# Expert layer 1 on four 64x64 tiles, router sums over image pairs on DVE, context by one-pass transposes, bias on two row strips

### What does this kernel compute?

```python
t = _to_tokens(x)                                    # (16, 256, 64)
t = t + _L1_attn_ref(_ln_t(t), fc_w, fc_b, score_w)  # causal over the 16 images
t = t + _L1_ffn_ref(_ln_t(t), Wr, br, W1, b1, g1, be1, m1, v1, W2, b2, g2, be2, m2, v2, Wo, bo)

def _L1_ffn_ref(x, Wr, br, W1, b1, ...):
    feat = jnp.mean(x, axis=0)                       # mean over the 16 images
    w = jax.nn.softmax(feat @ Wr + br, axis=-1)      # (256, 8), one weight for each pixel and expert
    h = jnp.einsum('bfd,edh->bfeh', x, W1) + b1
    h = jax.nn.relu(_bn(h, g1, be1, m1, v1))
    h = jnp.einsum('bfeh,ehk->bfek', h, W2) + b2
    h = jax.nn.relu(_bn(h, g2, be2, m2, v2))
    y = jnp.einsum('bfeh,ehd->bfed', h, Wo) + bo
    return jnp.einsum('bfed,fe->bfd', y, w)
```

### What was edited?

Layer 1 used two tiles of 64 rows and 128 columns for a duo; now it uses four of 64x64. The router's logits used sixteen matmuls, one for each pair of images; now DVE adds the four pairs of a block first (new stage `xr`) and four matmuls remain. The context went to channels by 32 ordinary matmuls with the identity, of 64 columns each; now by 16 transposes of 128 columns, which wait for the scan step by step. The expert bias went in by two matmuls for each of the four output banks, each over 16 rows and 64 columns; now, for each pixel half, by two matmuls of 32 rows and 128 columns on different row strips, one for each block. For this the router's weights are written twice, 32 columns apart, and the row parameters are loaded twice. ORDER is another list: among other things both blocks' first statistics come ahead of the first normalisation, the first `mix` comes two layer-1 stages earlier, and `t2.3` comes before `mix.4` instead of behind `mix.19`. The counts of `warm` (16) and `heat` (40) are the same.

```diff
-        row_par = sb("row_par", [Q * E, n_rows])
+        row_par = sb("row_par", [NK * STRIP, n_rows])      # STRIP = 32
...
-            sp.dma_start(row_par[:], row_params).then_inc(rows_loaded, 16)
+            sp.dma_start(row_par[0:STRIP], row_params).then_inc(rows_loaded, 16)
+            sp.dma_start(row_par[STRIP:2 * STRIP], row_params).then_inc(rows_loaded, 16)
...
+            def sum_pairs(n):
+                dve.wait_ge(xs_ready, n + 1)
+                x, two = xs[:, n // Q, n % Q], tile(f"xtwo{n}", P, 2, P)
+                V.tensor_tensor(two, x[:, 0:2, :], x[:, 2:4, :], ALU.add).then_inc(pairs_added, 1)
+                dve.wait_ge(pairs_added, n + 1)
+                V.tensor_tensor(tile(f"xsum{n // Q}{n % Q}", P, P), two[:, 0, :], two[:, 1, :], ALU.add).then_inc(xsum_ready, 1)
...
-                V.tensor_tensor(tile("wsoft", P, Q, E), ex, each(sm, P, Q, E), ALU.mult).then_inc(wt_ready, 1)
+                soft = tile("wsoft", P, NK * STRIP)
+                for s in range(NK):
+                    V.tensor_tensor(soft[:, s * STRIP:s * STRIP + Q * E].rearrange("p (q e) -> p q e", q=Q), ex,
+                                    each(sm, P, Q, E), ALU.mult).then_inc(wt_ready, 1)
...
             def context_out(n):
-                pe.wait_ge(ctx_ready, context_at(k, q, BK - 1))
                 for i in range(PK):
-                    for h in range(2):
-                        T.matmul(bank[OUT[k][q]][h * C:(h + 1) * C, i * P:(i + 1) * P], ctxs[:, k, q, 2 * i + h, :], w("ident"),
-                                 start=(i == 0), stop=False)
+                    pe.wait_ge(ctx_ready, context_at(k, q, 2 * i + 1))
+                    T.matmul(bank[OUT[k][q]][:, i * P:(i + 1) * P], pair_of(ctxs, k, q, i), w("ident"), is_transpose=True,
+                             start=(i == 0), stop=False)
...
                     for k in range(NK):
-                        pe.wait_ge(xs_ready, max(Q + 1, k * Q + q + 1))
-                        for i in range(PK):
-                            ins = T.matmul(bank[SMALL][:, q * E:(q + 1) * E], xs[:, k, q, i, :], w("wr"),
-                                           start=(k == i == 0), stop=(k == NK - 1 and i == PK - 1))
+                        pe.wait_ge(xsum_ready, max(Q + 1, k * Q + q + 1))
+                        ins = T.matmul(bank[SMALL][:, q * E:(q + 1) * E], tile(f"xsum{k}{q}", P, P), w("wr"),
+                                       start=(k == 0), stop=(k == NK - 1))
...
             def layer1(m):
                 for h in range(2):
                     own = slice(h * C, (h + 1) * C)
-                    ins = T.matmul(bank[Z1[h]][:], f1[own, e, :], xs[own, k, q], start=True, stop=True)
+                    for j in range(2):
+                        to = slice(j * C, (j + 1) * C)
+                        ins = T.matmul(bank[Z1[h]][to, :], f1[own, e, to], xs[own, k, q], start=True, stop=True)
                 ins.then_inc(z1_done, 1)
...
             def layer3(m):
-                if m % PER_OUT == 0:
-                    turned = tile("wT", Q * E, P).rearrange("p (o n) -> p o n", o=1).broadcast_to([Q * E, PK, P])
-                    for half in range(2):
-                        at = q * P + half * C
-                        T.matmul(bank[OUT[k][q]][half * C:(half + 1) * C, :], r_("bo")[:, at:at + C], turned, start=False, stop=False)
+                if m % (NK * PER_OUT) == 0:
+                    for s in range(NK):
+                        turned = tile("wT", NK * STRIP, P)[s * STRIP:(s + 1) * STRIP].rearrange("p (o n) -> p o n", o=1).broadcast_to([STRIP, PK, P])
+                        T.matmul(bank[OUT[s][q]][:], r_("bo", s)[:, q * P:(q + 1) * P], turned, start=False, stop=False)
```

More of the change, by code:

```diff
@@ L42 @@
 Q = 2
+STRIP = 32
 EPS = 1e-5
@@ L65 @@
 ORDER = [(s.split(".")[0], int(s.split(".")[1])) for s in """
[L66 to L77, removed]
@@ L78 @@
-    mix.20 mix.21 mix.22 mix.23 l2.15 mix.24 mix.25 mix.26 mix.27 mix.28 finish.1 mix.29 mix.30 mix.31 finish.2 finish.3
+    warm.0 warm.1 silu0.0 gn1.0 warm.2 warm.3 warm.4 gn1.1 warm.5 warm.6 gn1f.0 gn1f.1 silu0.1 xnorm.0 bn.0 xnorm.1 warm.7 silu.0 gn2.0
+    gn2f.0 warm.8 warm.9 norm0.0 warm.10 warm.11 warm.12 silu.1 warm.13 warm.14 conv.0 conv.1 silu.2 conv.2 conv.3 bnf.0 conv.4 silu.3
+    conv.5 gn2.1 conv.6 gn2f.1 norm0.1 ws.0 silu.4 silu.5 conv.7 conv.8 ws.1 ws.2 warm.15 ws.3 s2row.0 conv.9 conv.10 conv.11 conv.12
@@ new lines @@
+    conv.13 conv.14 gn3.0 silu.6 gn3f.0 win.0 ws.4 conv.15 silu.7 conv.16 conv.17 w2.0 heat.0 ws.5 heat.1 ynorm.0 heat.2 gna.0 heat.3
+    heat.4 ynorm.1 heat.5 heat.6 ws.6 heat.7 w3.0 gnaf.0 heat.8 heat.9 ws.7 wan.0 heat.10 heat.11 gate.0 heat.12 gate.1 outp.0 heat.13
+    heat.14 gn4.0 heat.15 heat.16 gn4f.0 heat.17 gn3.1 heat.18 x1.0 heat.19 tok.0 heat.20 gn3f.1 heat.21 ln1.0 heat.22 ln1.1 heat.23
+    heat.24 heat.25 win.1 hn.0 heat.26 ynorm.2 hch.0 heat.27 hn.1 w2.1 hch.1 fc.0 fc.1 score.0 heat.28 gna.1 cen.0 heat.29 coef.0 heat.30
@@ new lines @@
+    heat.31 w3.1 gnaf.1 cen.1 att.0 wan.1 scan.0 gate.2 gate.3 heat.32 ynorm.3 ln2.0 ln2.1 outp.1 heat.33 heat.34 heat.35 gn4.1 xn2.0
+    gn4f.1 xn2.1 heat.36 heat.37 xt.0 x1.1 heat.38 xr.0 heat.39 xt.1 l1.0 ln1.2 ln1.3 tok.1 l1.1 l2.0 l1.2 l2.1 hch.2 l1.3 hch.3 fc.2 l2.2
+    fc.3 xr.1 l1.4 hn.2 score.1 hn.3 coef.1 l2.3 l1.5 att.1 cen.2 scan.1 cen.3 l2.4 ln2.2 ln2.3 l1.6 l2.5 l1.7 xt.2 l2.6 xt.3 t2.0 xn2.2
+    l1.8 l2.7 xn2.3 xr.2 xr.3 t2.1 logits.0 l1.9 l2.8 wt.0 t2.2 wb.0 l2.9 l1.10 mix.0 mix.1 l1.11 l2.10 wb.1 l1.12 l2.11 mix.2 mix.3 t2.3
@@ L79 @@
+    l1.13 l2.12 mix.4 mix.5 mix.6 mix.7 mix.8 mix.9 mix.10 mix.11 mix.12 mix.13 l1.14 l2.13 mix.14 mix.15 l1.15 l2.14 mix.16 mix.17 l2.15
+    mix.18 mix.19 mix.20 mix.21 mix.22 mix.23 finish.0 mix.24 mix.25 mix.26 mix.27 mix.28 mix.29 finish.1 mix.30 finish.2 mix.31 finish.3
 """.split()]
@@ L100, in w, with r_ @@
             return par[0:rows, a:b]
-        row_par = sb("row_par", [Q * E, n_rows])
-        def r_(name):
+        row_par = sb("row_par", [NK * STRIP, n_rows])
+        def r_(name, strip=0):
             a, b = row_where[name]
-            return row_par[:, a:b]
+            return row_par[strip * STRIP:(strip + 1) * STRIP, a:b]
         xin = sb("xin", [P, PAIRS, PIX])
@@ L198, in conv_attention_experts @@
         xt_ready = sem("xt_ready")
+        pairs_added, xsum_ready = sem_list("pairs_added", "xsum_ready")
         xs_ready = sem("xs_ready")
@@ L527, in fold_weights @@
                 V.memset(tile("lowest", P, BK), LOWEST)
+                V.memset(tile("wsoft", P, NK * STRIP), 0.0)
                 V.memset(runmax[:, :, 0], LOWEST)
@@ L682, in routing_weights @@
                 step(V.reciprocal(sm, sm))
-                V.tensor_tensor(tile("wsoft", P, Q, E), ex, each(sm, P, Q, E), ALU.mult).then_inc(wt_ready, 1)
+                soft = tile("wsoft", P, NK * STRIP)
+                for s in range(NK):
+                    V.tensor_tensor(soft[:, s * STRIP:s * STRIP + Q * E].rearrange("p (q e) -> p q e", q=Q), ex,
+                                    each(sm, P, Q, E), ALU.mult).then_inc(wt_ready, 1)
             def weights_turned():
                 dve.wait_ge(small_ready, SMALL_AT["wt", 0])
-                V.tensor_copy(tile("wT", Q * E, P), bank[SMALL][0:Q * E, 0:P]).then_inc(small_free, 1)
+                V.tensor_copy(tile("wT", NK * STRIP, P), bank[SMALL][0:NK * STRIP, 0:P]).then_inc(small_free, 1)
             def weigh(m):
@@ L716, in _ @@
                 "logits": lambda k: routing_weights(), "mix": weigh, "finish": finish,
-                "wt": lambda k: weights_turned(),
+                "wt": lambda k: weights_turned(), "xr": sum_pairs,
             }
@@ L866, in context_out @@
                 k, q = n // Q, n % Q
-                free, count = {0: (xs_ready, Q + 1), 7: (y_ready, BK // 2 + 1), 1: (xs_ready, Q * NK),
-                               4: (small_free, SMALL_AT["wb", Q - 1])}[OUT[k][q]]
-                pe.wait_ge(free, count)
-                pe.wait_ge(ctx_ready, context_at(k, q, BK - 1))
+                if OUT[k][q] == 7:
+                    pe.wait_ge(y_ready, BK // 2 + 1)
+                elif OUT[k][q] == SMALL:
+                    pe.wait_ge(small_free, SMALL_AT["wb", Q - 1])
+                else:
+                    pe.wait_ge(xs_ready, Q + 1 + CHAIN[1].index(OUT[k][q]))
                 for i in range(PK):
-                    for h in range(2):
-                        T.matmul(bank[OUT[k][q]][h * C:(h + 1) * C, i * P:(i + 1) * P], ctxs[:, k, q, 2 * i + h, :], w("ident"),
-                                 start=(i == 0), stop=False)
+                    pe.wait_ge(ctx_ready, context_at(k, q, 2 * i + 1))
+                    T.matmul(bank[OUT[k][q]][:, i * P:(i + 1) * P], pair_of(ctxs, k, q, i), w("ident"), is_transpose=True,
+                             start=(i == 0), stop=False)
             def logits():
@@ L887, in weights_transposed @@
                 small(("wt", 0))
```

(12 more changed lines are left out.)

### What did one profiled run look like?

One profiled execution on the slowest core, in us unless ns is written; L12 is line 12 of the kernel. 1 busy time (PEld: TensorE's weight loads), 2 busy tenths in 40 slices (PEclk: granted clock), 3 DMA queues, 4 the chain that ended last, 5 costly groups with the idle time before them and its releaser, 6 DMA issues.

```text
span 170.5 us, 2730 instructions
## 1 busy us (share of the span) xinstructions
PE 153.3 (90%) x1013; PEld 69.6 (41%) x1017; DVE 97.3 (57%) x374; ACT 77.3 (45%) x131; POOL 31.9 (19%) x27
## 2 busy tenths in 40 slices
PE   6668899995898798899789899999999999999992
PEld 2222343651332364548245335355685432222420
DVE  0684895785768657189964305923102395696341
ACT  0005110505900426751159994798653796258020
POOL 7036202003210256030830600021300000000000
PEclk9987999999579999959999997899995999999999
DMA  5940000000000000000000000000000000200204
GB/s 117 424 204 0 2 4 0 4 0 0 0 6 0 0 0 0 4 2 0 0 0 2 0 0 4 0 0 0 4 0 0 0 4 0 62 0 4 62 0 123
DMA packets 3677, 4.39 MB, mean 26 GB/s; under 512 B 193, under 2 KB 3393, under 8 KB 3537
## 3 DMA queue, kind: packets, MB, share of 16 engines
q1 hardware_dynamic: 3520, 4.03, 6.5%
q10 hardware_dynamic: 144, 0.20, 0.8%
HBM read 3.18 MB, written 1.05 MB: 25 GB/s over the span
## 4 chain that ended last, share of the span: by engine, by line
PE 68%; DVE 18%; ACT 5%; POOL 3%; DMA 2%; issue 2%; ACTq 0%
PE bank L790 10%; PE bank L924 10%; PE bank L911 10%; PE bank L937 9%; PE bank L755 5%; PE bank L873 3%; DMA xin<-x 2%; PE bank L936 2%; PE bank L807 2%; PE bank L882 2%; PE bank L832 2%; DVE y L605 2%; PE bank L840 2%; PE bank L735 2%; DVE ctxs L667 2%
## 5 line engine op out<-in xcount | busy, mean ns | idle before, releaser
L397 ACT ACTIVATE h<-bank,s_bnb,s_bns 128x512 f32<-128x512 f32 x32 | 23.2, 780 | 8.5 <-PE bank L911 5.0
L755 PE MATMUL bank<-warm 128*128 128x512 bf16 x76 | 23.1, 442 | 1.7 <-ACT y L334 1.5
L911 PE MATMUL bank<-xs,par 64*128 64x512 f32 x64 | 18.9, 668 | 0.6 <-ACT h L397 0.5
L924 PE MATMUL bank<-h,f2s 64*64 64x512 f32 x128 | 19.1, 670 | 0.0
L790 PE MATMUL bank<-pad,w 32*64 32x512 f32 x288 | 17.4, 593 | 0.2 <-DVE pad L501 0.2
L755 PEld LDWEIGHTS bank<-warm 128*128 128x128 bf16 x80 | 8.2, 112 | 11.7 <-issue 6.0
L334 ACT ACTIVATE y<-bank,par 128x512 f32<-128x512 f32 x8 | 4.8, 688 | 16.0 <-PE bank L790 16.0
L748 PE MATMUL bank<-warm 128*128 128x512 bf16 x32 | 9.8, 461 | 1.3 <-POOL warm L301 1.3
L790 PEld LDWEIGHTS bank<-pad,w 32*64 32x64 f32 x288 | 7.7, 130 | 7.6 <-issue 5.9
L543 DVE BATCH_NORM_STATS2 s_ws<-y 128x6 f32<-128x64 f32 x64 | 8.8, 209 | 1.2 <-ACT y L334 1.0
L911 PEld LDWEIGHTS bank<-xs,par 64*128 64x128 f32 x64 | 4.9, 187 | 7.8 <-issue 4.1
(11 more groups left out here) (250 smaller groups left out, 263.7 us busy)
## 6 DMA issues: line engine op xcount, KB each, us to landing
par<-params SPq DMA_DIRECT2D x1, 1516.0 KB, 7.8
xin<-x SPq DMA_DIRECT2D x4, 256.0 KB, 4.4
out<-act SPq DMA_DIRECT2D x4, 256.0 KB, 2.2
w<-conv_w SPq DMA_DIRECT2D x1, 288.0 KB, 4.9
par<-params ACTq DMA_DIRECT2D x1, 193.5 KB, 3.6
row_par<-row_params SPq DMA_DIRECT2D x1, 80.0 KB, 7.7
```

Source lines behind the costliest of these rows:

```text
L397: A.activation(h1[(2 * m + h) % 4][:], bank[Z1[h]][:], ACT.Relu, bias=tile("bnb", P, 3 * EP)[:, col:col + 1], scale=tile("bns", P, 3 * EP) ...
L755: T.matmul(bank[Z1[0]][:], warm[:, 0:P], warm[:], start=True, stop=True)
L911: ins = T.matmul(bank[Z1[h]][:], f1[own, e, :], xs[own, k, q], start=True, stop=True)
L924: ins = T.matmul(bank[Z2[h]][at:at + C, :], f2s[rows, h, e, :], h1[(2 * m + h) % 4][rows, :], start=True, stop=True)
```

### How fast was the old version?

| what | value |
|---|---|
| median of 3 runs | 169.86 us (169.80 to 172.09) |
| the profiled execution's own time | 172.28 us |
| its span in the trace | 170.5 us |
| mean granted TensorE clock | 0.94 |
| PE busy | 153.3 us (90%) |
| DVE busy | 97.3 us (57%) |
| ACT busy | 77.3 us (45%) |
| POOL busy | 31.9 us (19%) |
| chain that ended last | PE 68%, DVE 18%, ACT 5%, POOL 3% |
| PE busy from 100 to 160 us | 59.9 of 60 us |
| DVE busy from 100 to 160 us | 30.0 of 60 us |
| ACT busy from 100 to 160 us | 38.1 of 60 us |

### What was predicted before the run?

TensorE was taken to bound the kernel from about 92 us to the last matmul. Terms of 8.4 us, less 1.2 us not expected to arrive, take 169.86 us to 162.7 us, range 159.5 to 166.6 us.

### Faster or slower?

The kernel now needs 4.9% less time.

| | before | after |
|---|---|---|
| median | 170.98 us (169.80 to 172.86, 4 runs) | 162.28 us (162.15 to 162.87, 4 runs) |
| ratio | | 0.951, 95% interval 0.947 to 0.956 |
| span of the profiled execution | 170.5 us | 160.4 us |
| its mean granted clock | 0.94 | 0.99 |
| PE busy | 153.3 us | 138.7 us |

The kernel is 8.7 us faster by these medians. The kernel before scatters more than the kernel after: against the 169.86 us of its first three runs the gain is 7.6 us, and in the two later sessions of experiments its own median was 170.95 and 171.85 us. The profiled execution of before was one of its longer ones (172.28 us), so the two traces differ by 10.1 us.

What follows compares the result with a forecast made beforehand.

Steps and rivals of the forecast that it cites:

- Where it acts: From about 92 us to the last matmul near 167 us TensorE is almost always busy; work shed there shortens the run.
- the half microsecond that the forecast set aside for the start: Ahead of 90 us, both blocks' statistics before the first normalisation may cost half a microsecond.
- The logits: Router logits on TensorE: 3.73 us for 32 instructions become an estimated 0.9 us for eight, so 2.8 us go.
- its second part: Layer 2 right behind the logits, 1.91 us where another takes 1.02 us: the clock dip shrinks, another 0.9 us.
- The context: Context to its four banks: 4.4 us in the chain become about 2.3 us with transposes, so 2.1 us go.
- The bias: Expert bias, 1.00 us for each of four banks: two stretches instead of four if row strips run at once, 2.0 us.
- Layer 1: Layer 1 on four 64x64 tiles, like layer 2: 1.06 us a duo becomes 1.02 us, 0.6 us in all.
- What was taken off: 1.2 us of the gain won't arrive: TensorE waits for ScalarE's ReLUs between 110 and 120 us, small delays before 90 us.
- The other outcome that the forecast named: ReLU chain and new early order hold TensorE back about 9 us, with clock dips; run ends at 171 us; no separate chance.

### Why was the prediction right, and which of its terms was mis-sized?

The kernel took 162.28 us after the change, where 162.7 us was forecast from 169.86 us. The forecast was that TensorE is full from about 92 us to its last matmul, that all four edits take work off it there, and that their terms add up to 8.4 us, of which 1.2 us would not arrive.

That the end value came so close is in part luck. The forecast was a gain of 7.2 us from a median of three runs that was low for the kernel before (later medians: 170.95 and 171.85 us); the measured gain is 7.6 us from that same base and 8.7 us by the medians of four runs.

**The main cause is the work taken off TensorE in the expert stage, and the logits are the largest part of it.** From the residual's tokens at 89.9 us to the last output addition the stage lasted 77.3 us before and 67.2 us after. With each edit undone alone, the stage was 4.07 us longer (logits), 2.18 us (bias), 1.82 us (context) and 1.48 us (layer 1): 9.6 us together, of the 9.9 us by which it was longer with all four undone in the same order of stages. By the medians of the whole kernel the four were 4.11, 1.66, 1.53 and 0.67 us, of which only the first stands clear of the scatter between sessions.

**Where it acts: right.** Over the stretches read from 92 us to the last matmul, TensorE was busy for 74.1 of 74.8 us in the profile before. With all new operations in the old order of stages the kernel took 162.17 us, with all old operations in the new order 171.36 us. So the new list of stages, long as it is in the diff, is worth nothing in the time of the whole kernel. Both profiled kernels also start their expert stage at about 90 us, so the half microsecond that the forecast set aside for the start was not needed.

**The logits: right, with its second part, which was larger.** The forecast was 2.8 us for the matmuls and 0.9 us for a clock that would no longer fall. Sixteen float32 matmuls of 8 columns each took 3.73 us, 117 ns an instruction, and the weight loads were busy for 3.77 of 3.80 us: the time goes into bringing in 128x128 weights for hardly any columns. Additions on DVE, which had room, are the cheaper place: DVE's busy time rose from 97.3 to 100.5 us, and the end didn't wait for it. Under "TensorEngine Tiling (Array Packing)", section "Instruction Overhead", the Trainium skill says that a matmul with one column takes as long as one with 60. The trace agrees in that so few columns don't set the time: the attention's scores, with 2 columns, take 118 ns an instruction (16 in 1.88 us), hardly other than the 117 ns here with 8.

The clock is the other part. In the three traces that have the sixteen matmuls (before, the kernel with only the logits put back, and the one with all old operations) the layer 2 that follows takes 1.71 to 1.91 us instead of 0.86 to 1.02 us, at a granted clock of 0.50 in the profile before. In the five traces with four matmuls it doesn't. With the logits alone put back the matmuls were 2.7 us longer and the work behind them 1.5 us. The forecast had counted only the layer 2 (0.9 us); the bank of context behind it, at 1.64 us for 0.95 us, was slowed too. What exactly in the sixteen matmuls lowers the clock was not tried.

**The context: right, a little high.** 2.1 us was forecast. With the 32 matmuls put back alone the stage grew by 1.8 us and the kernel by 1.5 us. The 4.4 us that the forecast took for the old form had one part at the lower clock, the 1.64 us just named, and 0.7 us of it belong to the logits.

**The bias: right.** 2.0 us was forecast if two strips of 32 rows run at once. They do: a pair takes 1.06 us and serves both blocks. Put back alone, the old form cost 1.7 us in the kernel and 2.2 us in the stage.

**Layer 1: the term that was mis-sized.** Forecast was 0.04 us for each of the sixteen layer-1 steps, 0.6 us in all, from the difference between one layer 1 and one layer 2 (1.06 and 1.02 us). The shapes of neighbours were left out. A layer 1 and a layer 2 next to each other take 2.08 us when the one has tiles of 64x128 and the other of 64x64, and 1.88 us when both have 64x64; the second of the two falls from 1.02 to 0.86 us. There are 14 such neighbours, but about half of their 2.8 us stands where TensorE waits for the ReLUs or for DVE's scan: with layer 1 alone put back on two tiles the stage grew by 1.5 us. The Trainium skill, "TensorEngine Tiling (Array Packing)", section "Key Properties", says: "Changing tiling mode (not just tile) drains the TensorE". The trace agrees in that a change of shape costs time, about 0.16 us here; whether it is a drain can't be seen in it.

**What was taken off: about right in size, half wrong in kind.** 1.2 us were taken off for TensorE waiting for ScalarE and for delays at the start. The start lost nothing. TensorE idles 2.2 us behind 92 us (1.4 us for layer 1's ReLU, 0.5 us for DVE's scan), where it idled 0.7 us before, so 1.5 us of the freed time became waits. The other outcome that the forecast named, TensorE held back by about 9 us, did not come. The old order of stages with the new operations had such waits as well, in other places.

**What was not in the sum.** The profiled execution of before ran 104 to 108 us at a granted clock of 0.57, and lost 1.6 us in a layer 1 and a layer 2 there, right behind the scores. No other kept trace has this, though the same scores stand ahead of it in all of them. Whether it is scatter or belongs to the old operations in the old order stays open, since only one trace of that kernel was kept. Its mean granted clock was 0.94 to 0.97 in 18 of its 20 executions beside the later experiments, and 0.97 to 0.99 in the ten with the same operations in the new order, so the new order may spare some stretches at the lower clock and lose as much in waits.

### What carries over to other kernels?

Where one engine is busy without a gap, add up what an edit takes off it, term by term, and check for each term whether it stands where the engine really has no wait; here a list of stages in a new order was worth nothing there. Matmuls with very few columns pay for their weights and may pay for the clock of what comes behind them: sum the operands on an idle engine first. When two kinds of matmul alternate, give both the same tile shape; it is worth something only where TensorE doesn't wait. A gain of 1 or 2 us drowns in the scatter between sessions, so compare the same stretch of the traces, and run the kernel that is compared against again beside each experiment.

### What did the runs show of the hardware?

- A layer of four tiles of 64x64 (float32, 512 columns) takes 1.02 us behind matmuls of another tile shape and 0.86 us behind the same shape, so the change of shape costs 0.16 us. Layer 3, with tiles of 128x64, shows the same: its first pair behind another shape takes 1.01 us, the next 0.86 us (1.87 us for two pairs). The forecast had nothing for it.
- Two row tiles may write the same PSUM bank at different partitions at the same time: layer 2 does so and still takes 0.86 us for its four float32 matmuls of 512 columns, less than one full 128x128 float32 matmul of 512 columns takes by itself in the trace of after (about 0.9 us, two in 1.81 us).
- Four float32 transposes of 128x128 took 0.44 to 0.59 us, eight ordinary float32 matmuls with the identity that do the same job 0.88 to 1.03 us.
- Sixteen float32 matmuls of 8 columns, 3.5 to 3.7 us with weight loads all through, were followed by half the clock in three traces of three, which cost 1.5 to 1.6 us of TensorE's time. The scores, eight matmuls of 2 columns in 1.9 us, stand twice in each kernel. Behind the first, half the clock was granted within 2 us in five traces of eight (a mean of 0.66 from 72 to 77 us), where the chain of the kernel before lies on DVE; behind the second in one of eight.
